# The order of the loads and of every engine's queue at the two ends of a hand-ordered kernel, laid out anew

## The chip, the cores and the metric

One core of a Trainium2 chip. The metric is the time of one execution in microseconds of device time, lower is better. The kernel has one launch; its inputs lie in device memory.

## What is computed

Two gated residual steps on `x` of shape (8, 256, 1024), float32, with a context of the same shape:

```python
x = x + tanh(g_xattn) * autocorrelation(layernorm(x), ctx, ctx)
x = x + tanh(g_ffn) * ffn(layernorm(x), W, b, A, B, probs)

# autocorrelation, H = 8 heads, per batch, head and channel, along the 256 rows:
corr = ifft(fft(q) * conj(fft(k))).real
w, idx = top_k(corr, 11); w = softmax(w)
out[pos] = sum_i w[i] * v[min(idx[i] + pos, L - 1)]

# ffn: a 1024 x 1024 linear layer and 16 low-rank experts
out = x @ W.T + b + einsum("bser,e,eor->bso", einsum("bsd,erd->bser", x, A), probs, B)
```

## The kernel before

**Attention in 16 units.** A batch entry `b` (8 of them) is cut into two units of 512 channels, `u = 2b, 2b + 1`. The Fourier transforms are matrix products with cosine and sine tables. A unit passes through these helpers, each a few instructions on one engine:

- queries: ScalarE's `row_sums(b)` and `row_squares(b)` make the statistics of an entry, GpSimd's `query_scales(b)` the scale and shift, ScalarE's `normalize_queries(u)` the rows, `fold_queries(u)` (GpSimd) sums and differences, TensorE's `query_spectra(u)` the transform.
- values: `fold_values(u)`, ScalarE's `round_values(u)`, `rest_of_values(u)` (the part lost in rounding), TensorE's `even_values(u)` and `odd_values(u)` into the one tile `vo_ps`, which `copy_even_values(u)` and `copy_odd_values(u)` (ScalarE) empty in turn.
- scores: VectorE's `score_products(u)`, `score_sums(u)`, TensorE's `scores(u)`, ScalarE's `copy_scores(u)`, VectorE's `unfold_scores(u)`, `first_tops(u)` and `last_tops(u)` (the 11 largest), ScalarE's `top_softmax(u)` and `all_exps(u)`, VectorE's `choose(u)`, GpSimd's `fold_weights(u)`.
- output: TensorE's `turn_weights(u)` (transposes), ScalarE's `copy_weights(u)`, `even_weights(u)`, `even_products(u)` (VectorE), `odd_weights(u)`, `odd_products(u)`, `product_sums(u)` (GpSimd, or VectorE for units 0, 14 and 15), `outputs(u)` into `vo_ps`, VectorE's `add_outputs(u)` onto the rows of x.

**The FFN in 16 row tiles `j`** of 128 rows; two tiles belong to a batch entry, whose two units must be done first. `output_sums(b)`, `output_squares(b)` (ScalarE) and `row_scales(b)` (GpSimd) give the statistics; for the last entry VectorE's `layer_stats` and `last_scales` do so. Then `normalize_rows(j)` (ScalarE), `turn_rows(j)` (eight transposes), `round_rows(j)` (ScalarE), `rest_of_rows(j)` (VectorE), `ffn_rounded(j)` (32 products, line 352) and `ffn_rest(j)` (16, line 359) into the one tile `fo_ps`, `gated_bias(j)` (GpSimd), `add_ffn(j)` (VectorE, line 985), and the store. `ffn_rounded(j)` waits until `add_ffn(j - 1)` has read `fo_ps` and until the weights are ready.

**Weights.** W comes in 8 parts `k`, each prepared in two halves, `n = 2k, 2k + 1`: TensorE's `prepare_weights(n)` forms the experts' product of A and B in a bank of `fo_ps`, VectorE's adds it to W, ScalarE's rounds (`w_hi`), GpSimd's takes the rest (`w_lo`). TensorE may do half `n` once VectorE has read half `n - 2`. A lies in the rooms of `xhat` and `gbias`: the bias is loaded, and the first row tile normalized, only after all 16 products. The first `normalize_rows(0)` waits for the bias.

**What sets the order.** Each engine's queue is written out by hand, the helpers as calls one after another, and each waits in place on semaphores. The middle of each queue is a loop over units `k`. TensorE's loop step is: `even_weights(k)`, `turn_rows(k-3)`, `even_values(k+2)`, `odd_weights(k)`, `query_spectra(k+2)`, `odd_values(k+2)`, `ffn_rounded(k-3)`, `scores(k+2)`, `outputs(k)`, `turn_weights(k+1)`, `ffn_rest(k-3)`. All large transfers are issued by SyncE's queue, in the order of its code; `load_queries(b)` waits until the queries of entry `b - 1` have been normalized, since there is one tile for them, and `load_values(b)` until both units' values of `b - 1` have been folded. What follows a waiting load in that queue waits too. Before the first real products TensorE runs 26 products on zeros.

## Time and profile before

| | |
|---|---|
| time, median of 3 runs | 521.5 us (518.92 to 522.24) |
| the profiled execution | 522.07 us |
| its span, first to last instruction | 520.3 us |
| TensorE busy | 484.6 us (93%) |
| VectorE busy | 388.6 us (75%) |
| GpSimd busy | 312.7 us (60%) |
| ScalarE busy | 292.5 us (56%) |
| granted TensorE clock, mean | 0.968 of full |
| memory traffic | 37.36 MB read, 8.39 MB written |

Times within the execution count from the span's start. Busy time is that of an engine's own instructions; "idle before" an instruction is the time that its engine stood still ahead of it, with the instruction or transfer that ended the wait. The granted clock is the share of full speed (2.4 GHz) that TensorE had.

### The profile page before, as it was taken

How to read it: one execution, taken by the hardware profiler on the slowest of the kernel's cores; microseconds unless marked ns; L12 is line 12 of the kernel's file. 1: busy time of each engine (PE TensorE's matmuls, PEld its weight loads, DVE VectorE, ACT ScalarE, POOL GpSimd, SP SyncE). 2: the span in 40 equal slices, each digit the busy share in tenths (PEclk: the TensorE clock that was granted, in tenths of full speed). 3: DMA queues.
4: the chain of work that ended last, by engine and by line, in shares of the span. 5: the costliest groups of instructions: out<-in, count | busy, mean ns of one | idle time of the engine just before them, and what ended most of it. 6: DMA issues, size and time to landing. Idle time of an engine off the chain costs nothing.

```text
span 520.3 us, 5956 instructions
## 1 busy us (share of the span) xinstructions
PE 484.6 (93%) x1914; PEld 325.0 (62%) x1914; DVE 388.6 (75%) x705; ACT 292.5 (56%) x592; POOL 312.7 (60%) x244
## 2 busy tenths in 40 slices
PE   8796976979799999999999999999999999999696
PEld 3453443444476767676777777767767677667574
DVE  1797699697889788887979796969797866748210
ACT  3449737576963885497639672966484525520200
POOL 1163848796989586858685968687867454120400
PEclk9999699899899999999999999999999999999699
DMA  7991023005300432043204320423020200100101
GB/s 255 407 414 66 0 81 122 0 1 203 122 0 1 162 122 81 0 159 125 82 1 140 144 82 1 150 79 135 1 81 1 81 10 32 42 27 14 42 40 41
DMA packets 11087, 46.13 MB, mean 89 GB/s; under 512 B 1712, under 2 KB 1712, under 8 KB 9136
## 3 DMA queue, kind: packets, MB, share of 16 engines
q1 hardware_dynamic: 10496, 45.75, 24.2%
q8 instruction: 15, 0.25, 0.2%
q14 instruction: 16, 0.13, 0.1%
q10 hardware_dynamic: 560, 0.00, 0.1%
HBM read 37.36 MB, written 8.39 MB: 88 GB/s over the span
## 4 chain that ended last, share of the span: by engine, by line
PE 73%; ACT 2%; POOL 2%; DVE 1%; DMA 1%; issue 1%; SPq 0%; POOLq 0%; DVEq 0%; ACTq 0%
PE fo_ps L352 24%; PE fo_ps L359 11%; PE vo_ps L331 4%; PE vo_ps L332 4%; PE tq_ps L264 4%; PE tq_ps L305 4%; PE tq_ps L339 3%; PE xw_ps L320 2%; PE xw_ps L319 2%; PE xw_ps L314 2%; PE xw_ps L324 2%; PE xw_ps L325 2%; DMA gbias<-in_b 1%; PE vo_ps L294 1%; PE vo_ps L293 1%
## 5 line engine op out<-in xcount | busy, mean ns | idle before, releaser
L352 PE MATMUL fo_ps<-w_hi,xT_r 128*128 128x512 f32 x256 | 83.4, 407 | 2.7 <-ACT xT_r L655 2.2
L352 PE MATMUL fo_ps<-w_lo_r,xT_r 128*128 128x512 f32 x256 | 81.6, 400 | 0.0
L1224 POOL TENSOR_TENSOR prob<-left 128x512 f32<-128x512 f32 x32 | 40.1, 1274 | 53.7 <-DVE left L920 53.7
L359 PE MATMUL fo_ps<-w_hi,xT_r 128*128 128x512 f32 x256 | 64.8, 405 | 0.0
L352 PEld LDWEIGHTS fo_ps<-w_hi,xT_r 128*128 128x128 f32 x256 | 48.7, 192 | 16.5 <-ACT xT_r L655 3.4
L352 PEld LDWEIGHTS fo_ps<-w_lo_r,xT_r 128*128 128x128 f32 x256 | 49.1, 192 | 12.1
L359 PEld LDWEIGHTS fo_ps<-w_hi,xT_r 128*128 128x128 f32 x256 | 47.3, 188 | 12.3 <-issue 1.9
L1207 POOL TENSOR_TENSOR KV_r<-KV,KV_r 128x1024 fp32r<-128x1024 f32 x15 | 35.8, 2388 | 30.6 <-ACT KV_r L572 30.6
L1230 POOL TENSOR_TENSOR WX<-WX 128x1024 f32<-128x1024 f32 x13 | 31.3, 2408 | 33.2 <-DVE WX L938 33.2
L624 ACT ACTIVATE WX<-xw_ps,pairs 128x1024 f32<-128x1024 f32 x16 | 17.8, 1113 | 42.3 <-PE xw_ps L314 42.3
L655 ACT ACTIVATE xT_r<-tq_ps 128x1024 fp32r<-128x1024 f32 x16 | 16.4, 1027 | 44.6 <-PE tq_ps L339 38.4
L331 PE MATMUL vo_ps<-WX,inv 128*128 128x512 f32 x64 | 33.9, 612 | 6.8 <-POOL WX L1231 4.1
L1213 POOL TENSOR_TENSOR xr<-xr,gbias 128x1024 f32<-128x1024 f32 x16 | 38.0, 2378 | 3.2 <-ACT xhat L648 3.2
L985 DVE TENSOR_TENSOR xr<-xr,fo_ps 128x1024 f32<-128x1024 f32 x16 | 19.4, 1213 | 24.8 <-PE fo_ps L359 24.8
L592 ACT ACTIVATE corr<-tq_ps 128x512 f32<-128x512 f32 x16 | 9.5, 595 | 48.5 <-PE tq_ps L305 48.5
L890 DVE TENSOR_TENSOR corr<-corr,tq_ps 128x512 f32<-128x512 f32 x16 | 11.0, 686 | 34.2 <-ACT corr L592 34.2
L929 DVE TENSOR_TENSOR WX<-xw_ps,V 128x1024 f32<-128x1024 f32 x16 | 19.6, 1224 | 20.3 <-PE xw_ps L320 10.4
L332 PE MATMUL vo_ps<-WX,inv 128*128 128x512 f32 x64 | 33.6, 607 | 0.0
L305 PEld LDWEIGHTS tq_ps<-inv,QX 128*128 128x128 f32 x256 | 30.8, 192 | 4.4 <-DVE QX L885 2.0
L305 PE MATMUL tq_ps<-inv,QX 128*128 128x128 f32 x256 | 31.4, 276 | 0.4 <-DVE QX L885 0.3
L1231 POOL TENSOR_TENSOR WX<-WX 128x1024 f32<-128x1024 f32 x13 | 31.8, 2443 | 0.0
L648 ACT ACTIVATE xhat<-xr,shift,rstd 128x1024 f32<-128x1024 f32 x16 | 19.7, 1234 | 18.5 <-POOL shift L1182 17.1
(134 smaller groups left out, 1199.8 us busy)
## 6 DMA issues: line engine op xcount, KB each, us to landing
vt<-in_ctx SPq DMA_DIRECT2D x8, 1024.0 KB, 6.8
xr<-in_x SPq DMA_DIRECT2D x16, 512.0 KB, 4.1
out<-xr SPq DMA_DIRECT2D x16, 512.0 KB, 2.9
xq_sb<-in_xq SPq DMA_DIRECT2D x7, 1024.0 KB, 6.2
vl<-in_v_last SPq DMA_DIRECT2D x8, 512.0 KB, 4.3
w_lo<-in_W SPq DMA_DIRECT2D x8, 512.0 KB, 15.7
xq_sb<-in_xq SPq DMA_DIRECT2D x2, 512.0 KB, 6.3
xr<-in_B SPq DMA_DIRECT2D x1, 1024.0 KB, 12.8
```

The source lines that it names most:

```text
L264: mm(tq_ps[:, n, :], tab[:, c:c + P], src[:, :], start=True, stop=True).then_inc(q_full, 1)
L305: last = mm(tq_ps[:, n, cols], QX[:, plane, cols], inv[:, c:c + P], start=True, stop=True)
L331: mm(vo_ps[:, n, :], inv[:, c0:c0 + P], WX[:, p0, :], start=True, stop=False)
L332: last = mm(vo_ps[:, n, :], inv[:, c1:c1 + P], WX[:, p1, :], start=False, stop=True)
L352: mm(fo_ps[:, q, :], xT_hi[:, k, :], wt[:, k, q * HALF:(q + 1) * HALF], start=(k == 0 and wt is w_hi), stop=False)
L359: last = mm(fo_ps[:, q, :], xT_lo[:, k, :], w_hi[:, k, q * HALF:(q + 1) * HALF], start=False, stop=(k == KD - 1))
L648: nc.scalar.activation(xhat[:, :], x_tile(b, r), ACT.Identity, bias=shift[1][:, b, r:r + 1], scale=rstd[1][:, b, r:r + 1]).then_inc(xhat_d ...
L1207: ptt(KV_r[:, 0::2, :], KV[:, 0::2, :], KV_r[:, 1::2, :].bitcast(F32), ALU.subtract).then_inc(kv_lo, 1)
L1213: ptt(x_tile(j // 2, j % 2), x_tile(j // 2, j % 2), gbias[:, :], ALU.add).then_inc(gb_added, 1)
L1224: ptt(prob[:, :, f * P:(f + 1) * P], left[:, :, 0:P], left[:, :, P:L], op).then_inc(fold_step, 1)
L1230: ptt(WX[:, 0:4:2, :], WX[:, 0:4:2, :], WX[:, 1:4:2, :], ALU.add).then_inc(p2s_done, 1)
L1231: ptt(WX[:, 4:8:2, :], WX[:, 4:8:2, :], WX[:, 5:8:2, :], ALU.subtract).then_inc(p2s_done, 1)
```

## The change

Only the order of calls in the five queues changes. No helper changes, none is added or dropped, and no size, tile or semaphore differs.

- **Loads.** The queries of entry 1 are loaded between W's parts 3 and 4, its values ahead of the row tiles of x of entries 0 and 1. `load_queries(3)` and `load_queries(4)` move one place ahead; `load_values(6)` ahead of `load_queries(6)`; `load_queries(7)` behind `store(6)` and `load_values(7)`.
- **The front**, all engines: the preparations of the weights are taken later and more evenly, units 1 to 4 earlier. `turn_rows(0)` goes ahead of `turn_weights(3)`.
- **The loop of TensorE** starts one unit earlier, with `ffn_rounded` ahead of `odd_values`. VectorE's loop has `last_tops` ahead of `odd_products`. ScalarE's loop is written out unit by unit, with the statistics at other places.
- **The end**: `outputs(15)` goes ahead of `ffn_rounded(13)`, and units 13 to 15 are finished between earlier row tiles.

```diff
             sp.dma_start(inv[:, :], inverse).then_inc(ld_inv, 16)
-            for k in range(2, KD):
+            for k in range(2, 4):
                 sp.dma_start(W_sum[:, k, :], W[k * P:(k + 1) * P]).then_inc(ld_W[k], 16)
+            load_queries(1)
+            for k in range(4, KD):
+                sp.dma_start(W_sum[:, k, :], W[k * P:(k + 1) * P]).then_inc(ld_W[k], 16)
+            load_values(1)
             first_rows(0)
             first_rows(1)
-            load_queries(1)
-            load_values(1)
             load_queries(2)
             load_values(2)
+            load_queries(3)
             after_weights(2)
-            load_queries(3)
             load_values(3)
+            load_queries(4)
             store(0)
-            load_queries(4)
             load_values(4)
...
```

TensorE:

```diff
             prepare_weights(0)
+            prepare_weights(1)
             odd_values(0, ve_evac, 1)
-            prepare_weights(1)
             scores(0, qp_done, 2)
             prepare_weights(2)
+            query_spectra(1, corr_done, 2)
+            even_values(1, vo_evac, 1)
             prepare_weights(3)
+            scores(1, qp_done, 4)
+            odd_values(1, ve_evac, 2)
             prepare_weights(4)
-            even_values(1, vo_evac, 1)
-            query_spectra(1, corr_done, 2)
+            turn_weights(0)
             prepare_weights(5)
-            odd_values(1, ve_evac, 2)
+            even_weights(0, wf_done, 1)
             prepare_weights(6)
-            prepare_weights(7)
-            scores(1, qp_done, 4)
-            prepare_weights(8)
-            turn_weights(0)
-            even_weights(0, wf_done, 1)
-            prepare_weights(9)
-            prepare_weights(10)
             odd_weights(0, p2e_done, 2)
...
             odd_weights(2, p2e_done, 6)
+            query_spectra(4, corr_done, 8)
             even_values(4, vo_evac, 4)
+            odd_values(4, ve_evac, 5)
             prepare_weights(14)
             prepare_weights(15)
-            query_spectra(4, corr_done, 8)
-            odd_values(4, ve_evac, 5)
             outputs(2, vo_evac, 5)
             scores(4, qp_done, 10)
+            turn_rows(0, corr_done, 10)
             turn_weights(3, p2o_done, 6)
             even_weights(3, wf_done, 4)
-            turn_rows(0, corr_done, 10)
             even_values(5, x1_step, 9)
+            query_spectra(5, ft_lo, 1)
             odd_weights(3, p2e_done, 8)
-            query_spectra(5, ft_lo, 1)
+            ffn_rounded(0)
             odd_values(5, ve_evac, 6)
-            ffn_rounded(0)
...
                 query_spectra(k + 2, ft_lo, k - 2)
+                ffn_rounded(k - 3)
                 odd_values(k + 2, ve_evac, k + 3)
-                ffn_rounded(k - 3)
...
             ffn_rounded(12)
-            outputs(14, vo_evac, 16)
-            turn_weights(15, p2o_done, 30)
+            odd_weights(15, p2e_done, 32)
             turn_rows(13, ft_lo, 13)
-            even_weights(15, wf_done, 16)
             ffn_rest(12)
-            odd_weights(15, p2e_done, 32)
+            outputs(15, x1_step, 45)
             ffn_rounded(13)
-            outputs(15, x1_step, 45)
             ffn_rest(13)
```

ScalarE, the front in its new order from the first normalization on (added and kept lines alike):

```
normalize_queries(0), round_table, round_values(0), normalize_queries(1), copy_even_values(0),
prepare(0), copy_odd_values(0), copy_scores(0), round_values(1), row_sums(1), copy_even_values(1),
top_softmax(0), row_squares(1), all_exps(0), copy_scores(1), normalize_queries(2), double_last(1),
copy_odd_values(1), prepare(1), copy_weights(0), prepare(2, 3, 4), round_values(2), top_softmax(1),
constant_term(0), normalize_queries(3), all_exps(1), copy_even_values(2), prepare(5), row_sums(2),
copy_weights(1), row_squares(2), ...
all_exps(3), round_values(5), normalize_rows(0), prepare(12), copy_scores(4), prepare(13, 14),
row_sums(3), round_rows(0), copy_weights(3), prepare(15), row_squares(3), ...
```

VectorE, the front likewise:

```diff
             prepare_weights(0)
             fold_values(1)
+            unfold_scores(0)
+            first_tops(0)
             prepare_weights(1)
-            prepare_weights(2)
-            unfold_scores(0)
-            prepare_weights(3)
-            first_tops(0)
-            prepare_weights(4)
-            last_tops(0)
-            prepare_weights(5)
             score_products(1)
             score_sums(1)
-            prepare_weights(6)
+            last_tops(0)
+            prepare_weights(2)
             choose(0)
...
```

## Rows read from the trace of the kernel before

**Rows 1.** The page, parts 1 and 2: totals, and the transfer rate in 40 slices of 13 us.

```profile
PE 484.6 (93%) x1914; PEld 325.0 (62%) x1914; DVE 388.6 (75%) x705; ACT 292.5 (56%) x592; POOL 312.7 (60%) x244
...
GB/s 255 407 414 66 0 81 122 0 1 203 122 0 1 162 122 81 0 159 125 82 1 140 144 82 1 150 79 135 1 81 1 81 10 32 42 27 14 42 40 41
```

**Rows 2.** Busy us by stretch: length, PE, PEld, DVE, ACT, POOL, clock, DMA share, GB/s.

```profile
190.02:216.62 26.60, 26.60 (x115) 18.80 (x115) 22.33 (x42) 15.60 (x33) 19.85 (x16) 1.00 0.19 73
...
17.75:145.45 127.70, 107.54 (x349) 59.45 (x350) 105.90 (x205) 84.35 (x180) 86.83 (x72) 0.92 0.34 129
...
442.69:515.50 72.81, 66.55 (x259) 48.13 (x257) 31.86 (x42) 14.58 (x28) 10.43 (x7) 0.93 0.07 29
```

**Rows 3.** TensorE's timeline, front: start, us, line, operation, idle before and releaser.

```profile
51.76 1.97 PE L314 MATMUL xw_ps<-tab,prob 128*128 128x128 f32 x8 [3.83 <-POOL prob L1224]
...
90.18 1.22 PE L331 MATMUL vo_ps<-WX,inv 128*128 128x512 f32 x2 [4.08 <-POOL WX L1231]
...
134.42 1.12 PE L319 MATMUL xw_ps<-WX,tab 128*128 128x512 f32 x2 [2.81 <-ACT WX L624]
...
145.44 0.63 PE L352 MATMUL fo_ps<-w_hi,xT_r 128*128 128x512 f32 x2
```

**Rows 4.** TensorE's timeline, end: first products of row tile 10, transposes of tile 14.

```profile
410.18 1.03 PE L352 MATMUL fo_ps<-w_hi,xT_r 128*128 128x512 f32 x2
...
484.77 1.97 PE L339 MATMUL tq_ps<-tab,xhat 128*128 128x128 f32 x8 [3.21 <-ACT xhat L648]
```

**Rows 5.** SyncE's queue, timeline: the issue of the second entry's queries.

```profile
24.05 0.33 SPq L168 DMA_DIRECT2D xq_sb<-in_xq  x1
```

**Rows 6.** ScalarE's timeline: `row_sums(1)`, first and last part of softmax of unit 0.

```profile
38.66 1.06 ACT L528 ACTIVATE scrap<-xq_sb 128x1024 bf16<-128x1024 f32 x1 [1.95 <-DMA xq_sb<-in_xq]
...
43.45 0.19 ACT L598 ACTIVATE heads<-top 128x4 f32<-128x4 f32 x1
...
46.09 1.70 ACT L617 ACTIVATE prob<-corr,heads 128x256 f32<-128x256 f32 x4
```

**Rows 7.** VectorE's timeline, front: products of unit 0 and what follows; tops of unit 0.

```profile
22.65 1.23 DVE L879 TENSOR_TENSOR QX<-tq_ps,V 128x1024 f32<-128x1024 f32 x1 [1.86 <-ACT V L580]
...
26.25 0.74 DVE L870 SCALAR_TENSOR_TENSOR w_lo<-w_lo,pairs,fo_ps 128x512 f32<-128x512 f32 x1
...
32.93 1.40 DVE L900 MAX8 top<-corr 128x8 f32<-128x256 f32 x4
...
37.40 0.73 DVE L870 SCALAR_TENSOR_TENSOR w_lo<-w_lo,pairs,fo_ps 128x512 f32<-128x512 f32 x1
```

**Rows 8.** The page, part 5: GpSimd's `fold_weights` and first half of `product_sums`.

```profile
L1224 POOL TENSOR_TENSOR prob<-left 128x512 f32<-128x512 f32 x32 | 40.1, 1274 | 53.7 <-DVE left L920 53.7
...
L1230 POOL TENSOR_TENSOR WX<-WX 128x1024 f32<-128x1024 f32 x13 | 31.3, 2408 | 33.2 <-DVE WX L938 33.2
```

**Rows 9.** The chain of waits in order of time: start, us, what.

```profile
121.58 6.72 DMA gbias<-in_b
...
199.32 7.46 PE fo_ps L352 x32
...
212.01 0.87 PE xw_ps L314 x8
...
212.88 3.73 PE fo_ps L359 x16
...
487.85 10.44 PE fo_ps L352 x32
```

**Rows 10.** GpSimd's timeline: a product sum beside the next group's VectorE instruction.

```profile
149.30 2.86 POOL L1231 TENSOR_TENSOR WX<-WX 128x1024 f32<-128x1024 f32 x1
```

**Rows 11.** VectorE's timeline: the sum beside it, `add_ffn(9)`, the last unit's `add_outputs`.

```profile
149.81 2.90 DVE L885 TENSOR_TENSOR QX<-QX 128x512 f32<-128x512 f32 x1
...
408.04 1.21 DVE L985 TENSOR_TENSOR xr<-xr,fo_ps 128x1024 f32<-128x1024 f32 x1
...
477.87 1.22 DVE L953 TENSOR_TENSOR xr<-xr,vo_ps 128x1024 f32<-128x1024 f32 x1 [1.79 <-PE vo_ps L332]
```

## The prediction: what the new order gives at each end

> **What bounds the kernel now.** I read the page's totals first: TensorE is busy 484.6 of 520.3 us [rows 1]. Then the busy time by stretch [rows 2]: a steady period of 26.6 us (one unit of attention and one row tile of the FFN) is filled completely, at full clock. The loss lies at the two ends. From 17.75 to 145.45 TensorE is busy 107.5 of 127.7 us at a granted clock of 0.92: 20.2 us idle and about 0.08 x 127.7 = 10 us of slow clock. From 442.69 to 515.50 it is busy 66.6 of 72.8 us at 0.93: 6.3 idle and 5.1 slow. So some 30 us can be won in front and 11 at the end, none in the middle, and an order can lose what it likes there. Third, TensorE's timeline and the chain of waits, for where the stalls lie: 3.8 us ahead of the first transposed weights at 51.76, 4.1 ahead of `outputs(1)` at 90.18, 2.8 ahead of `even_weights(3)` at 134.42 [rows 3], and at the end 3.2 ahead of `turn_rows(14)` and 1.1 behind it [rows 4, 9].
>
> **The change, part by part.** The instructions stay the same; only their order moves. I follow the new order by hand on each queue with the durations of before; the times below are estimates of that kind, on the clock of before.
>
> *The second entry's queries.* Before, SP issued them at 24.05, behind all of W and x [rows 5], and ScalarE, which has `row_sums(1)` ahead of `top_softmax(0)`, idled 1.95 us and began at 38.66; softmax began at 43.45, the exponentials ended at 47.8, 4.3 us later [rows 6]. Now the load stands behind W's part 3 and waits for `normalize_queries(1)`. ScalarE does that before `copy_even_values(0)`, once the first fold has ended at 17.6, so SP issues at 19.3. Ahead lie 8.0 MB by the sizes in the code, of which 0.255 x 13 + 0.407 x 6.3 = 5.9 MB have moved [rows 1]; 2.1 MB and its own 1.05 MB at 0.41 MB/us land it at 27, not at 38.6. W's parts 4 to 7 stand behind that wait and land by 32; part 4 is first read after 70. The queue is never dry, so moving the bytes costs nothing. The values wait for `fold_values(1)` (29.4), as before, and land at 36 ahead of x, first used at 65.
>
> *The first unit's chain.* Up to `scores(0)` at 26.4 nothing changes. VectorE now takes `unfold_scores(0)` and `first_tops(0)` (4.5 us, 32.93 to 37.40 before [rows 7]) straight after `fold_values(1)`, at 29.35: 2.3 us earlier, three preparations being moved behind. `scores(1)` starts at 39.9: `copy_even_values(1)` ends at 36.1 and the products and sums take 3.6 us (22.65 to 26.25 [rows 7]). ScalarE: `row_sums(1)` 30.4, copy, softmax at 36.1, squares, exponentials to 42.9; `choose(0)` to 44.1, `fold_weights(0)` 2.5 us [rows 8] to 46.7. `turn_weights(0)` thus comes at 46.7 against 51.76: 5.1 us earlier, but with four preparations (6.9 us of TensorE) still to do. They go into waits further on.
>
> *Units 1 to 3.* The same walk gives `outputs(0)` at 61.2. `outputs(1)` waits for GpSimd's `product_sums(1)`: VectorE has `odd_products(1)` done at 76.6, and two instructions of 2.41 us [rows 8] bring it to 81.5 (before 90.18). `scores(3)` is at 95.3. `odd_values(4)` waits for `copy_even_values(4)` (ve_evac) until 104.65, takes 1.4, and the last two preparations (1.72 each) end at 109.5. On ScalarE the new order puts `row_sums(2)` ahead of `copy_weights(1)`: its load leaves when `normalize_queries(3)` is done (56.8) and lands at 63, so the queue stands still from 59.8. Behind it only `copy_weights(1)` is urgent, and that waits for `turn_weights(1)` at 65.6: free, with 0.3 us to spare.
>
> *The bias.* It goes into the room of A, so it still waits for the last preparation. Before it was issued at 121.58 and landed at 128.3 [rows 9]; now 11 us earlier, landing at 117.3. Behind this wait on ScalarE stand `copy_scores(4)`, `row_sums(3)` and `copy_weights(3)`, and on TensorE everything behind `turn_rows(0)`, which is now ahead of `turn_weights(3)`. ScalarE scales the bias and normalizes (1.1 + 1.2) to 119.6, then one preparation, `copy_scores(4)`, two more, `row_sums(3)`, `round_rows(0)` and `copy_weights(3)`: 0.5 + 0.5 + 1.0 + 2.4 + 0.9 + 1.1 = 6.4, to 126.0. TensorE had ended `scores(4)` at 115.2 and has 1.8 us of transposes for it (0.87 each for rows and weights): idle 4.4 us ahead of `turn_rows(0)` and 4.7 ahead of `even_weights(3)` (126.1, before 134.42). Weights, values, spectra and odd weights (1.7 + 1.9 + 1.7 + 1.7) follow. `ffn_rounded(0)` starts at 133.2, before at 145.44 [rows 3], with `odd_values(5)` (1.4) left over: 10.9 us won, and 11.3 one period later. I take 11.3.
>
> What the walk leaves out: first, the clock. After the 3.8 us stall the eight transposes took 1.97 us, where eight take 0.87 at full speed [rows 3, 9]: half the clock. The two stalls at 115 to 126 will do the same. `even_weights(3)` and what follows it until the array is fast cost 2.5 us more; part of the first slow stretch lies in idle time. Second, VectorE and GpSimd collide: a `score_sums` half of 0.7 us took 2.90 while GpSimd's 2.86 us sum ran [rows 10, 11]. In the new front `choose(0)` and `product_sums(0)` fall on GpSimd's preparations (128x512, 1.27 us by the row of that size [rows 8]) and are on the chain: 0.75 us each, about half an instruction, 1.5 together. Bounds: nothing, and 2.2 each as in that row. The front's sum: 11.3 - 2.5 - 1.5 = 7.3 us; from 3 (clock 5, collisions 4) to 11.
>
> The page "SBUF — State Buffer" of the Trainium skill (SBUF: two separate sides) calls the ports that the two engines share an exclusive lock, held for the whole instruction. The trace agrees: VectorE's 2.90 us end at 152.71, 0.55 after GpSimd's sum. By that rule the two collisions cost up to a whole preparation each, 2.5 us, and the sum below would be 14.0 instead of 15.0; it speaks against short VectorE sums where GpSimd runs without a break.
>
> *The middle.* In the loop `ffn_rounded` now comes before `odd_values`. FFN then needs fo_ps 1.4 us earlier. Before, one period already had it so: FFN went on at 410.18 without a gap, `add_ffn` having ended at 409.25 [rows 4, 11]: 0.9 us to spare. `outputs` follows `odd_values` by only the 1.8 us of `scores`, and ScalarE's copy takes 1.0. `last_tops` ahead of `odd_products` delays GpSimd's product sums by 1.8 us; it idled 33.2 us ahead of 13 of them, 2.6 each [rows 8]. So zero; up to 0.5 us a period, 3 in all, if ScalarE's squares are late.
>
> *The end.* Before, `outputs(15)` stood behind `ffn_rounded(13)` and only 3.7 us of FFN covered the chain from its adds (477.87 [rows 11]) over statistics, scales and `normalize_rows(14)` to `turn_rows(14)` at 484.77; then slow clock: eight transposes in 1.97 us instead of 0.87, and `ffn_rounded(14)` in 10.44 us instead of 7.46 ([rows 4, 9]). Now `outputs(15)` stands ahead of `ffn_rounded(13)`; 7.46 + 3.73 = 11.2 us [rows 9] cover a chain of 6.9. Walking on from the last common point (`turn_weights(13)`, end at 399.1): 0.35 of waiting for `copy_weights(13)`, 0.35 at `even_weights(15)`, 0.25 at `outputs(15)`, 1.1 at each of the last two tiles, last matmul at 507.8 instead of 515.5. Checked by its terms: 3.2 idle, 1.1 + 3.0 clock, and about 0.4 elsewhere make 7.7. Lower bound 4, if `product_sums(15)` comes late and the wait moves to `outputs(15)`.
>
> Sum: 7.3 + 7.7 = 15.0 us. The profiled execution took 522.07 (span 520.3 and 1.8 around it), which gives 507.1; it lies 0.6 above the median of the three runs (521.5), which gives 506.5.
>
> **Rivals.**
> *A, only the end is won.* The two waits around 115 to 126 grow: everything there hangs on the bias, and ScalarE has `row_sums(3)` (2.4 us) and `round_rows(0)` before `copy_weights(3)`. If collisions, clock and this queue eat the front, 8 us are left: 514 (511 to 518). For it speaks that 9 us of new idle stand in one place; against it that the bias itself is 11 us earlier.
> *B, the full walk.* No collision, clock lost only in idle time: 19 us, 502.5 (499 to 502). For it: before, the losses in front already include such collisions.
> *C, no change.* The order only moves stalls: preparations done later push the bias and the first FFN back to 145. It would need the last preparation at 120.7 as before, though TensorE reaches it with less idle time: 521. Against it: the preparations' chain has 10 us of play.
> *D, slower.* In the loop `copy_odd_values` misses `outputs` because ScalarE's statistics (4.8 us in one period of two) now stand between the even copy and it. The work between is 8 to 11.6 us, the time for it 11.7. It decides from 2.9 us a period on: over the loop's 7 periods that eats the 15 us and 5 more, 527. The walk has the fullest period (both output statistics and `normalize_queries(9)`) just fit, done 0.2 us before `odd_values` is.
>
> **How the numbers follow.** Forecast (502 to 511) 0.60; A 0.20; B or better 0.09; C 0.07; D 0.04. The range leaves out half of B, part of A's upper end, C and D: 499 to 515. A change of 1% is about what a measurement of this kernel tells from none: below 516.3 lie the forecast, B and most of A, 0.86; within 1% C and the rest of A, 0.10; slower 0.04.
>
> **What would show it.** Queries of the second entry issued near 19 and `row_sums(1)` near 30; `turn_weights(0)` near 47; `outputs(1)` near 82 (81 to 85); bias issued at 110 to 113; `ffn_rounded(0)` at 133 to 138; periods of 26.6 us without a stall; no stall above 1.2 us after 480 and the last tiles at clock 1.00. It would be wrong if the bias were issued after 117, if TensorE idled in the loop, or if the wait ahead of `turn_rows(14)` only moved to `outputs(15)`.

## The result, and the profile after

The changed kernel takes 511.63 us, median of four runs (510.78 to 512.31), against 520.32 us before (four runs, 518.92 to 522.24). The ratio is 0.9835, with a 95% interval of 0.9814 to 0.9857: 8.7 us faster. The forecast was 506.5 with a range of 499 to 515, so the time lies inside the range and 5 us above the forecast. Of the 15.0 us that were forecast, 8.7 came.

The profiled executions differ by 520.3 - 510.5 = 9.8 us of span. I split them at two instructions that both kernels have, by TensorE's instructions in the chain of waits ("before" and "after" are the times at which each stretch ends):

| stretch | before | after | won | forecast |
|---|---|---|---|---|
| front, up to `scores(5)` | 153.07 | 149.21 | 3.9 | 7.3 |
| middle, to the end of `turn_weights(13)` | 399.1 | 395.8 | -0.6 | 0 |
| from there to the last product | 515.5 | 505.72 | 6.5 | 7.7 |

Totals of the changed kernel, parts 1 and 2 of its page, as in [rows 1]:

```profile
PE 480.0 (94%) x1914; PEld 322.2 (63%) x1914; DVE 406.1 (80%) x705; ACT 293.4 (57%) x592; POOL 324.7 (64%) x244
...
GB/s 252 408 379 124 82 0 125 43 40 247 1 0 20 146 121 86 0 83 156 134 1 84 21 268 1 82 2 247 42 31 53 53 31 42 0 42 42 42 41 42
```

TensorE does 4.6 us less (slow clock that is gone), while VectorE's busy time rose from 388.6 to 406.1 us for the same instructions. That rise was not forecast; the last section takes it up.

Busy time by stretch, columns as in [rows 2] (length, PE, PEld, DVE, ACT, POOL, clock, DMA share, GB/s):

```profile
17.73:140.20 122.47, 104.82 (x343) 58.35 (x344) 105.18 (x209) 83.81 (x180) 85.32 (x71) 0.93 0.36 135
...
110.00:140.00 30.00, 22.23 (x75) 13.55 (x74) 22.42 (x53) 24.96 (x60) 23.52 (x22) 0.83 0.30 106
...
193.00:219.60 26.60, 26.60 (x115) 18.81 (x114) 24.09 (x42) 16.70 (x24) 20.03 (x15) 1.00 0.11 40
...
395.80:505.72 109.92, 106.58 (x450) 77.68 (x448) 64.16 (x99) 33.49 (x65) 33.17 (x23) 1.00 0.09 34
```

The period in the middle is full, 26.60 of 26.60 us. The end runs at clock 1.00. The front is still the poor part: between 110 and 140 us TensorE stands idle for 7.8 us and has a clock of 0.83.

TensorE's timeline in the front (start, us, idle before and what ended it), to set beside [rows 3]:

```profile
28.05 2.02 PE L307 MATMUL tq_ps<-inv,QX 128*128 128x128 f32 x16
...
41.53 2.85 PE L307 MATMUL tq_ps<-inv,QX 128*128 128x128 f32 x16 [1.94 <-DVE QX L923]
...
48.98 1.09 PE L316 MATMUL xw_ps<-tab,prob 128*128 128x128 f32 x8 [0.69 <-POOL prob L1306]
...
84.62 1.12 PE L333 MATMUL vo_ps<-WX,inv 128*128 128x512 f32 x2 [0.65 <-POOL WX L1313]
...
126.59 1.94 PE L341 MATMUL tq_ps<-tab,xhat 128*128 128x128 f32 x8 [6.56 <-DVE corr L930]
...
131.44 2.08 PE L321 MATMUL xw_ps<-WX,tab 128*128 128x512 f32 x2 [1.20 <-ACT WX L615]
...
139.79 1.04 PE L354 MATMUL fo_ps<-w_hi,xT_r 128*128 128x512 f32 x2
```

The transposed weights of unit 0 come at 48.98 (forecast 46.7, before 51.76), `outputs(1)` at 84.62 (81.5, before 90.18). Then one stall of 6.56 us stands ahead of `turn_rows(0)` at 126.59, which was forecast at 119.6. After it the eight transposes take 1.94 us, and `even_weights(3)` 2.08 us for products that took 1.12 before: half the clock.

The loads did what was forecast. SyncE's queue issues the second entry's queries at 19.27 (forecast 19.3, before 24.05 [rows 5]), ScalarE begins `row_sums(1)` on them at 32.00 without waiting for them, and softmax of unit 0 at 37.66, not at 43.45 [rows 6]. The forecast had 30.4 and 36.1; both come 1.6 us late, by a slow start (half clock for some 3 us from 19 us on) that experiment 6 takes out (30.51 and 36.16 there):

```profile
19.27 0.33 SPq L168 DMA_DIRECT2D xq_sb<-in_xq  x1
...
32.00 1.04 ACT L519 ACTIVATE scrap<-xq_sb 128x1024 bf16<-128x1024 f32 x1
...
37.66 0.20 ACT L589 ACTIVATE heads<-top 128x4 f32<-128x4 f32 x1
```

The end in TensorE's timeline, where [rows 4] had the 3.21 us stall and the transposes of 1.97 us:

```profile
463.89 1.12 PE L333 MATMUL vo_ps<-WX,inv 128*128 128x512 f32 x2 [0.43 <-DVE WX L983]
...
478.64 1.03 PE L341 MATMUL tq_ps<-tab,xhat 128*128 128x128 f32 x8
...
480.79 0.73 PE L354 MATMUL fo_ps<-w_hi,xT_r 128*128 128x512 f32 x2 [1.11 <-ACT xT_r L646]
...
494.24 0.73 PE L354 MATMUL fo_ps<-w_hi,xT_r 128*128 128x512 f32 x2 [1.11 <-ACT xT_r L646]
```

`outputs(15)` waits 0.43 us, the transposes of row tile 14 at 478.64 wait for nothing, and the last two tiles wait 1.11 us each, as forecast (0.25 and 1.1).

### The profile page after: what moved, and what is told of

It reads as the page before. It is cut to its first block, busy times and chain, and to the rows that moved or that the text cites. A ratio compares the mean times of both kernels' runs of the same rounds, so it can differ in the third digit from the quotient of the medians.

```text
span 510.5 us, 5956 instructions
## 1 busy us (share of the span) xinstructions
PE 480.0 (94%) x1914; PEld 322.2 (63%) x1914; DVE 406.1 (80%) x705; ACT 293.4 (57%) x592; POOL 324.7 (64%) x244
## 4 chain that ended last, share of the span: by engine, by line
PE 76%; POOL 7%; DVE 6%; ACT 5%; DMA 3%; issue 3%; SPq 0%; ACTq 0%; DVEq 0%; POOLq 0%
PE fo_ps L354 22%; PE fo_ps L361 10%; PE vo_ps L333 5%; PE vo_ps L334 5%; PE tq_ps L266 5%; PE tq_ps L307 4%; PE xw_ps L316 3%; PE xw_ps L321 3%; PE xw_ps L326 2%; PE xw_ps L327 2%; PE xw_ps L322 2%; PE tq_ps L341 2%; PE fo_ps L255 2%; DMA pairs<-in_g_ffn 1%; POOL KV_r L1289 1%
## 5 line engine op out<-in xcount | busy, mean ns | idle before, releaser
L354 PE MATMUL fo_ps<-w_lo_r,xT_r 128*128 128x512 f32 x256 | 80.4, 395 | 0.0
L1312 POOL TENSOR_TENSOR WX<-WX 128x1024 f32<-128x1024 f32 x13 | 31.3, 2408 | 41.7 <-DVE WX L976 41.7
L1313 POOL TENSOR_TENSOR WX<-WX 128x1024 f32<-128x1024 f32 x13 | 35.8, 2752 | 0.0
L333 PE MATMUL vo_ps<-WX,inv 128*128 128x512 f32 x64 | 33.0, 597 | 1.5 <-DVE WX L983 0.8
L923 DVE TENSOR_TENSOR QX<-QX 128x512 f32<-128x512 f32 x16 | 33.0, 2064 | 0.0
L334 PE MATMUL vo_ps<-WX,inv 128*128 128x512 f32 x64 | 32.7, 592 | 0.0
L577 ACT ACTIVATE V<-vo_ps 128x1024 f32<-128x1024 f32 x16 | 16.2, 1015 | 25.2 <-PE vo_ps L296 25.2
L571 ACT ACTIVATE V<-vo_ps 128x1024 f32<-128x1024 f32 x16 | 16.3, 1021 | 22.2 <-PE vo_ps L284 22.0
```

Of the source, the lines that this page charges most:

```text
L333: mm(vo_ps[:, n, :], inv[:, c0:c0 + P], WX[:, p0, :], start=True, stop=False)
L334: last = mm(vo_ps[:, n, :], inv[:, c1:c1 + P], WX[:, p1, :], start=False, stop=True)
L354: mm(fo_ps[:, q, :], xT_hi[:, k, :], wt[:, k, q * HALF:(q + 1) * HALF], start=(k == 0 and wt is w_hi), stop=False)
L923: tt(QX[:, 2, :], QX[:, 2, :], QX[:, 3, :], ALU.subtract).then_inc(qs_done, 1)
L1312: ptt(WX[:, 0:4:2, :], WX[:, 0:4:2, :], WX[:, 1:4:2, :], ALU.add).then_inc(p2s_done, 1)
L1313: ptt(WX[:, 4:8:2, :], WX[:, 4:8:2, :], WX[:, 5:8:2, :], ALU.subtract).then_inc(p2s_done, 1)
```

## The experiments

"Ratio" is against the kernel before on the same chip, with its 95% interval; its median in these comparisons was 519.1 to 520.3 us. Times in the front are read in one profiled execution each. A gain against the changed kernel is the difference of two medians that were not taken side by side; through the ratios the same gains come out up to 0.6 us larger or smaller, so differences of that size are not shown.

### 1. The loads alone put back

```diff
             for k in range(2, 4):
                 sp.dma_start(W_sum[:, k, :], W[k * P:(k + 1) * P]).then_inc(ld_W[k], 16)
-            load_queries(1)
...
-            load_values(1)
             first_rows(0)
             first_rows(1)
+            load_queries(1)
+            load_values(1)
```

> The changed kernel with the second entry's queries and values loaded at their old place, behind all of W and the row tiles of x. Theory (the load is what lets the first unit's softmax start early): ScalarE's row_sums(1) starts at 38 to 39 us instead of 32.0 and blocks copy_even_values(1), which stands behind it, to 41; everything behind is 4 to 5 us later, 515.5 to 516.5 us against 511.6. Rival (the load was hidden, the order of the queues alone gives the gain): row_sums(1) starts late, but ffn_rounded(0) keeps its place at 140 within 1 us, 511 to 512.5 us.

Measured: 516.56 us, ratio 0.992 [0.989, 0.9949]. The early load is worth 516.56 - 511.63 = 4.9 us (4.4 by the ratios), as the theory said. `row_sums(1)` starts at 38.43 and `ffn_rounded(0)` at 143.84 instead of 139.79, which rules the rival out. TensorE's timeline shows where it is lost: the order is now made for early queries, and `scores(1)` waits for them.

```profile
45.44 3.78 PE L307 MATMUL tq_ps<-inv,QX 128*128 128x128 f32 x16 [7.31 <-DVE QX L923]
```

### 2. `outputs(15)` put back behind `ffn_rounded(13)`

```diff
-            outputs(15, x1_step, 45)
             ffn_rounded(13)
+            outputs(15, x1_step, 45)
```

(and VectorE's `add_outputs(15)` back behind `rest_of_rows(13)`)

> The changed kernel with two pairs of calls swapped back: outputs(15) behind ffn_rounded(13) on TensorE, add_outputs(15) behind rest_of_rows(13) on VectorE. Theory (the end's gain is the cover of the last entry's statistics by ffn_rounded(13)): a stall of 3 us ahead of turn_rows(14) and slow clock behind it, some 4 us, come back: 517.5 to 518.5 us against 511.6, the stretch from turn_weights(13) to the last matmul 116 instead of 109.9. Rival (the gain at the end is the sum of many small moves of units 13 to 15): at most 2 us, 512 to 514.

Measured: 518.0 us, ratio 0.9958 [0.9936, 0.9981]: 6.4 us more than the changed kernel, as much as the end had won. TensorE's timeline has the stall of before again, and the slow transposes and products behind it:

```profile
481.98 1.97 PE L341 MATMUL tq_ps<-tab,xhat 128*128 128x128 f32 x8 [3.20 <-ACT xhat L639]
...
485.06 1.22 PE L354 MATMUL fo_ps<-w_hi,xT_r 128*128 128x512 f32 x2 [1.11 <-ACT xT_r L646]
```

The stretch from `turn_weights(13)` to the last product takes 116.9 us (116 expected). The two swaps together carry nearly the whole gain of the end; they were not separated.

### 3. The scores of unit 4 copied ahead of the first normalization

```diff
+            copy_scores(4)
             normalize_rows(0)
             prepare_weights(12)
-            copy_scores(4)
```

> The changed kernel with ScalarE's copy_scores(4) ahead of normalize_rows(0). Tests the wait that the prediction overlooked: turn_rows(0) needs unfold_scores(4), which needs copy_scores(4), which stood behind the bias. Theory A (that wait alone is worth its 2.6 us): turn_rows(0) starts at 124.1 instead of 126.6 and the time falls by 2.6 to 509. Theory B (behind it stands ScalarE's own row of row_sums(3), round_rows(0) and copy_weights(3)): turn_rows(0) starts at 124.1, but even_weights(3) only at 130.0 instead of 131.4; 510.2, a gain of 1.4.

Measured: 509.45 us, ratio 0.9796 [0.9765, 0.9828], 2.2 us less than the changed kernel. The releaser changes from VectorE's correction to ScalarE's row tile:

```profile
122.48 1.97 PE L341 MATMUL tq_ps<-tab,xhat 128*128 128x128 f32 x8 [3.84 <-ACT xhat L639]
...
128.18 1.52 PE L321 MATMUL xw_ps<-WX,tab 128*128 128x512 f32 x2 [2.35 <-ACT WX L615]
```

So TensorE did wait for `copy_scores(4)` and `unfold_scores(4)`, which stood behind the bias. What is left is the wait for the bias itself. The 2.2 us lie between the two theories. This execution began without the slow start (`scores(0)` at 26.83, not 28.05), so its times are best set beside those of experiment 6: `turn_rows(0)` comes 2.4 us earlier (124.88), `even_weights(3)` and `scores(5)` 1.5 us (129.73, 147.35), which is theory B's 1.4.

### 4. The bias scaled later

```diff
                 if j == 0:
-                    scale_bias()
                     act.wait_ge(prep_full, 2 * KD)
...
             row_squares(3)
             double_last(3)
+            scale_bias()
```

> The changed kernel with the scaling of the bias moved out of normalize_rows(0), behind double_last(3) on ScalarE; normalize_rows(0) then waits only for the last preparation. Theory (what stands behind the bias is the front's largest remaining loss): normalize_rows(0) runs at 119.1 instead of 122.8, turn_rows(0) at 122.7, even_weights(3) at 126.6 instead of 131.4; with less slow clock the time falls by 5 to 6 us, to 506. Rival (units, not the bias, hold the front: fold_weights(3) ends at 124.2 and w_lo is complete only near 134): ffn_rounded(0) moves from 140.4 to 138 at best, a gain of 2, 509.5.

Measured: 507.21 us, ratio 0.9746 [0.9715, 0.9776], 4.4 us less. The stall is 3.42 us instead of 6.56, and `even_weights(3)` behind it comes at full clock, 1.13 us. What ends the stall is still VectorE's correction, now behind its `add_outputs(2)`, which ran from 119.55 to 122.09:

```profile
123.55 1.66 PE L341 MATMUL tq_ps<-tab,xhat 128*128 128x128 f32 x8 [3.42 <-DVE corr L930]
...
128.12 1.13 PE L321 MATMUL xw_ps<-WX,tab 128*128 128x512 f32 x2 [1.20 <-ACT WX L615]
```

### 5. The loop with `odd_values` ahead of `ffn_rounded` again

```diff
-                ffn_rounded(k - 3)
                 odd_values(k + 2, ve_evac, k + 3)
+                ffn_rounded(k - 3)
```

> The changed kernel with TensorE's loop in its old order, odd_values(k + 2) ahead of ffn_rounded(k - 3). Theory (the middle is filled by TensorE alone and its order is worth nothing): periods of 26.6 us, 511 to 512.5 us as the changed kernel (511.6). Rival (the new order of the loop gives ScalarE and VectorE air and saves stalls): stalls of TensorE in the loop, over 1 us in all, and over 513.

Measured: 511.93 us, ratio 0.9839 [0.9809, 0.9868]: as the changed kernel. TensorE waits 0.92 us at 167.96 and 0.25 us at 195.05 in the loop, for `copy_even_values`, where the changed kernel waits only 0.23 us in the whole loop. With 1.17 us of stalls the rival's first sign did appear, its time (over 513) did not. This move is worth at most about 1 us, less than these runs can tell.

### 6. Two more rounds of products on zeros at the start (30 products for 26)

```diff
-EARLY = 13
+EARLY = 15
```

> The changed kernel with 30 products on zeros ahead of the first real ones instead of 26 (0.43 us each), so that TensorE idles 1.4 us instead of 3.1 before query_spectra(0). In some profiles so far (the changed kernel's, e4_bias_later's) the clock fell to half at 19 us for some 3 us, in the others it did not. Theory (the fall comes from that idle stretch): full clock from 17 to 24 us, scores(0) at 26.4 instead of 28.05, median 0.5 to 1.5 us below 511.6. Rival (it comes from elsewhere, or its 1.6 us are regained behind): as 511.6 within 0.4.

Measured: 510.05 us, ratio 0.9813 [0.979, 0.9835], 1.6 us less. Busy time in the first stretch, the changed kernel first, this one second:

```profile
16.00:24.00 8.00, 6.27 (x15) 3.76 (x16) 4.48 (x6) 4.04 (x6) 2.52 (x2) 0.79 1.03 413
```

```profile
16.00:24.00 8.00, 7.16 (x20) 3.35 (x19) 6.88 (x8) 4.20 (x6) 3.04 (x2) 1.00 1.03 412
```

The granted clock is 1.00 there instead of 0.79, and `scores(0)` starts at 26.73, not 28.05. The changed kernel's profiled execution had stood idle for 3.14 us ahead of its first real products, this one for 0.49. The kernel before stood idle for 2.81 us there and kept its clock, so at this place the stall lies at the edge: of the kernels with 26 products, the profiles of the changed kernel and of experiments 4, 5 and 9 show the fall, those of experiments 1 to 3 do not. The gain of 1.6 us is therefore one of a place that goes either way, and the difference of the medians can be less in other runs: it is 1.1 us by the ratios, whose intervals overlap (0.979 to 0.9835 here, 0.9814 to 0.9857 for the changed kernel).

### 7. All of these together

Experiments 3, 4 and 6, and on ScalarE the last preparations, `round_rows(0)` and `copy_weights(3)` ahead of `row_sums(3)`:

```diff
-            row_sums(3)
-            round_rows(0)
-            copy_weights(3)
             prepare_weights(15)
+            round_rows(0)
+            copy_weights(3)
+            row_sums(3)
```

> The changed kernel with copy_scores(4) ahead of normalize_rows(0), the bias scaled behind double_last(3), prepare_weights(15), round_rows(0) and copy_weights(3) ahead of row_sums(3) on ScalarE, and 30 products on zeros. Theory (three waits in one chain): even_weights(3) at 125 and ffn_rounded(0) at 133, where the last w_lo is ready, instead of 140.4; 504.5 to 505.5 us. Rival (e4_bias_later took all there is): 506.5 to 507.5.

Measured: 507.09 us, ratio 0.976 [0.9737, 0.9784]: no better than experiment 4 alone, so the expected sum failed. TensorE still waits for VectorE's correction (behind `add_outputs(2)`, as in experiment 4), and half the clock follows, now in `even_weights(3)`. The 1.5 us that the full clock at the start had given are lost there: `scores(5)` comes at 143.83, in experiment 4 at 144.07.

```profile
122.02 1.06 PE L341 MATMUL tq_ps<-tab,xhat 128*128 128x128 f32 x8 [3.42 <-DVE corr L930]
...
125.88 2.08 PE L321 MATMUL xw_ps<-WX,tab 128*128 128x512 f32 x2 [1.20 <-ACT WX L615]
```

### 8. The kernel before, with the bias scaled later

```diff
             row_squares(3)
             prepare_weights(14)
+            scale_bias()
```

(and taken out of `normalize_rows`, as in experiment 4)

> The kernel before with the bias scaled behind prepare_weights(14) instead of inside normalize_rows(0). Theory (before, TensorE's scores(4) ended at 130.4 and held the next copy as long as the bias did; the bias wait came onto the critical path only with the new order): even_weights(3) stays at 134.4 within 0.5 us, the time within 0.5 us of the kernel before. Rival (3 us of waiting for the bias on ScalarE cost 3 us there too): 3 us faster, 517.

Measured: 520.51 us, ratio 1.002 [1.0003, 1.0036]. The same move that brings 4.4 us in the new order brings nothing in the old. There `copy_scores(4)`, which stands behind the bias in ScalarE's queue, now waits for TensorE's `scores(4)` instead, and `even_weights(3)` behind it stands still for 2.77 us, before 2.81:

```profile
129.37 0.60 ACT L592 ACTIVATE corr<-tq_ps 128x512 f32<-128x512 f32 x1 [3.99 <-PE tq_ps L305]
```

`turn_rows(0)` itself stood behind `turn_weights(3)` and `even_weights(3)` and had time to wait. The wait for the bias was made critical by the change.

### 9. The last maxima put back behind the odd products

```diff
-                last_tops(k)
                 odd_products(k - 1)
+                last_tops(k)
```

> The changed kernel with one edit in VectorE's order in the loop: the last parts' maxima (last_tops) stand again behind the odd products, as in the kernel before. In the changed kernel's trace the second half of the query scores' sums took 2064 ns on average against 886 ns before, each time beside a long operation of GpSimd. Theory: this is a collision that the new order makes, hidden because TensorE is full there. With the old order the mean falls to some 0.9 us, VectorE's busy time falls by some 15 us, and the time stays that of the changed kernel, 511.6 us, within 1 us. Rival: the collisions delay something that TensorE waits for, and the time falls by more than 1 us, to 510.5 or less; or the maxima then come too late for ScalarE, and it rises by more than 1 us.

Measured: 512.16 us, ratio 0.9837 [0.9804, 0.987]: no difference to the changed kernel. Groups of VectorE by line (busy us, mean ns), the second half of the score sums, changed kernel first:

```profile
L923 DVE TENSOR_TENSOR QX<-QX 128x512 f32<-128x512 f32 x16 | 33.0, 2064 | 0.0
```

```profile
L923 DVE TENSOR_TENSOR QX<-QX 128x512 f32<-128x512 f32 x16 | 21.9, 1372 | 0.0
```

The mean falls to 1372 ns, not to 0.9 us. The edit reaches only the loop, units 7 to 11, and the five sums that follow it there are all free again; five more, in steps that the change wrote out by hand, still collide, two of them (units 13 and 14) behind the same pair of calls in its new order, and one (unit 5) that collided before as well [rows 11]:

```profile
227.35 0.68 DVE L923 TENSOR_TENSOR QX<-QX 128x512 f32<-128x512 f32 x1
...
359.74 2.89 DVE L923 TENSOR_TENSOR QX<-QX 128x512 f32<-128x512 f32 x1
```

Against the forecast of 15 us, VectorE's busy time fell by 7.9 (406.1 to 398.2). For these five collisions it holds that they are hidden, since the time does not move; the other five were not taken out.

### 10. The kernel before, with the new loads alone

```diff
-            for k in range(2, KD):
+            for k in range(2, 4):
                 sp.dma_start(W_sum[:, k, :], W[k * P:(k + 1) * P]).then_inc(ld_W[k], 16)
+            load_queries(1)
+            for k in range(4, KD):
+                sp.dma_start(W_sum[:, k, :], W[k * P:(k + 1) * P]).then_inc(ld_W[k], 16)
+            load_values(1)
             first_rows(0)
             first_rows(1)
-            load_queries(1)
-            load_values(1)
```

> The kernel before with one part of the change alone: the head of SyncE's queue, with the second entry's queries between the parts of W and its values ahead of two tiles of x. Every engine's own order stays. Theory: the old orders were made for late queries, so scores(1) can't move up; what moves is row_sums(1) on ScalarE (38.66 us before) to some 36.7 us and with it turn_weights(0) (51.76 us) to some 49.7 us, 2 us earlier. The time is 518 us, 2 us under that of before. Rival 1: later waits of the front swallow it, and the time is that of before, 520 us, within 1 us. Rival 2: the load alone is worth what its removal cost the changed kernel, 4 to 5 us, and the time is 515.5 to 516.5 us.

Measured: 516.69 us, ratio 0.9932 [0.9911, 0.9953]: 3.4 us faster than before in the medians, between the two theories. Its TensorE timeline:

```profile
49.56 1.09 PE L316 MATMUL xw_ps<-tab,prob 128*128 128x128 f32 x8 [1.77 <-POOL prob L1226]
...
64.03 1.13 PE L333 MATMUL vo_ps<-WX,inv 128*128 128x512 f32 x2 [1.49 <-DVE WX L947]
```

`turn_weights(0)` came 2.2 us earlier, as expected. But the stall is now 1.77 us instead of 3.83, and the clock does not fall: the transposes take 1.09 us and not 1.97 [rows 3], and `outputs(0)` stands at 64.03 against 69.79, 5.8 us earlier. The expectation left out those 3.6 us of slow clock. The 5.8 us are still there at `scores(5)` (147.10 against 152.91 in the timeline). The medians show less, 3.4 us: the profiled execution here (515.3 us) is the shortest of its seven, that of before (522.07) near the longest of its own. The likely reason is that the slow clock of before is not there in full in every execution: its runs above 521 us have a mean granted clock of 0.968, those below 520 us one of 0.974 to 0.977. Their profiles were not taken.

### 11. The combined kernel, its idle time filled

```diff
+            def fill(n):
+                pe.wait_ge(prep_sum, 2 * KD)
+                for _ in range(n):
+                    mm(fo_ps[:, 0, :], tab[:, 0:P], tab[:, 0:512], start=True, stop=True)
...
+            fill(3)
             turn_rows(0, corr_done, 10)
             turn_weights(3, p2o_done, 6)
+            fill(1)
             even_weights(3, wf_done, 4)
```

(each `mm` is two products in the trace, so the four are eight by the count that has 26 at the start)

> The combined kernel (scores copied first, bias loaded later, 15 products early, and the few orders moved with them: 507.1 us) with four filler products of TensorE: three ahead of turn_rows(0), one ahead of even_weights(3), where TensorE stood idle for 3.42 and 1.20 us and where products of 128x128 then took twice as long until about 130 us. The fillers' results are used by nothing. Theory: the idle time made the clock fall there, so with the fillers the granted clock is 1.00 between 110 and 140 us, even_weights(3) takes its usual time, and the time falls by some 2.4 us to 504.7 us. Rival: what binds there is VectorE's add_outputs(2) and unfold(4) up to 121 us and the last low part of the weights at 132.7 us; then the clock is full, and the time stays at 507 us, within 0.7 us.

Measured: 504.74 us (504.74 to 504.76 in four runs), ratio 0.9705 [0.968, 0.973]: 2.35 us less than experiment 7, as expected, and the fastest of all. Busy time between 110 and 140 us, experiment 7 first, this one second, then this one's timeline:

```profile
110.00:140.00 30.00, 25.38 (x90) 15.64 (x89) 25.59 (x54) 27.13 (x64) 24.32 (x23) 0.89 0.30 106
```

```profile
110.00:140.00 30.00, 28.37 (x107) 17.07 (x106) 27.16 (x54) 27.03 (x64) 26.95 (x24) 1.00 0.30 106
```

```profile
125.21 1.12 PE L326 MATMUL xw_ps<-WX,tab 128*128 128x512 f32 x2 [0.38 <-ACT WX L622]
...
132.87 0.71 PE L359 MATMUL fo_ps<-w_hi,xT_r 128*128 128x512 f32 x2 [0.40 <-POOL w_lo_r L1307]
```

The clock is 1.00 instead of 0.89, and `even_weights(3)` takes 1.12 us instead of 2.08. `turn_rows(0)` stands at 122.03, as in experiment 7: the fillers cost nothing, because TensorE would have waited. The bound that the rival named is seen, but at 0.40 us only (the last low part of the weights, `w_lo_r`).

### 12. Four more moves on top

```diff
             choose(3)
+            unfold_scores(4)
             add_outputs(2)
-            unfold_scores(4)
...
+            odd_values(5, ve_evac, 6)
             ffn_rounded(0)
-            odd_values(5, ve_evac, 6)
```

(and GpSimd's `fold_weights(3)` and `fold_queries(5)` earlier. The move of `odd_values(5)` is one in TensorE's queue; the expectation calls it ScalarE's.)

> The filled kernel above with four moves of order besides: VectorE unfolds the scores of entry 4 ahead of adding the outputs of entry 2, GpSimd folds the weights of entry 3 and the queries of entry 5 earlier, and ScalarE makes entry 5's odd values ahead of rounding the first hidden tile. Theory: in the combined kernel's trace turn_rows(0) waits for VectorE's correction, which stands behind the adding of outputs that ended at 120.56 us, so this wait becomes 1 to 2 us shorter, and the time is about 1 us under the filled kernel's, some 503.7 us. Rival: what is added behind these moves (the outputs of entry 2, later by 2.5 us) is waited for as long, and the time is the filled kernel's within 0.7 us.

Measured: 507.25 us, ratio 0.9762 [0.9737, 0.9786]: 2.5 us slower than experiment 11, which neither side expected. `turn_rows(0)` did come without a wait, 1.06 us earlier (120.97), but the last move put a new stall there:

```profile
120.97 1.04 PE L346 MATMUL tq_ps<-tab,xhat 128*128 128x128 f32 x8
...
135.23 0.47 PE L299 MATMUL vo_ps<-KV_r,vtab_hi 128*128 128x512 f32 x1 [2.26 <-ACT V L578]
...
136.70 0.63 PE L359 MATMUL fo_ps<-w_hi,xT_r 128*128 128x512 f32 x2
```

`odd_values(5)` waits 2.26 us for ScalarE to empty the tile of the even values, and `ffn_rounded(0)` behind it starts at 136.70 instead of 132.87. In the order that the change made, the 7.5 us of FFN cover just this wait. The four moves were not tried one by one.

## Why the prediction was right, and where it fell short

**The loads: right.** Issue at 19.27 for 19.3; `turn_weights(0)` 47.5 in experiment 6 for 46.7. Taking them back costs 4.9 us.

**The front's walk: right up to the third unit.** Experiment 6 is the changed kernel without the slow start. Against the walk it is late by 0.3 at `scores(0)`, 0.8 at `turn_weights(0)`, 1.3 at `outputs(0)` and 1.6 at `outputs(1)` (83.12 for 81.5). The collisions were forecast at 1.5 us. In the changed kernel's own profile both are seen. VectorE's `choose(0)` runs beside GpSimd's preparation:

```profile
44.38 1.96 DVE L958 SCALAR_TENSOR_TENSOR left<-left,prob 128x1024 f32<-128x1024 f32 x1 [0.52 <-ACT prob L608]
...
43.98 1.28 POOL L1300 TENSOR_TENSOR w_lo_r<-w_lo,w_hi 128x512 fp32r<-128x512 f32 x1
```

It takes 1.96 us, where the same instruction took 1.2 us on average before: 0.7 us are lost, the half instruction that was taken, and not a whole one. `product_sums(0)` loses 0.5 us: its first half takes 1.71 us, where 1.23 is usual:

```profile
61.08 1.71 DVE L982 TENSOR_TENSOR WX<-WX 128x1024 f32<-128x1024 f32 x1
```

A third was not forecast: `choose(2)` takes 2.09 us at 90.82. From `outputs(1)` to `odd_values(4)` 2 us more are lost (108.23 for 104.65). In that stretch TensorE waits four times, 0.5 to 1.2 us each; the walk names only the last of these waits.

**The failed step: "then one preparation, `copy_scores(4)`, ..." and `turn_rows(0)` at 119.6.** The prediction let `turn_rows(0)` go as soon as its rows were normalized. It also waits until the scores' tile is free (`corr_done` 10), that is for VectorE's `unfold_scores(4)`, which waits for ScalarE's `copy_scores(4)`. The working listed `copy_scores(4)` as queued behind the bias and did not ask who waits for it. The chain of waits shows the whole path:

```profile
115.69 5.95 DMA gbias<-in_b
...
122.78 1.22 ACT xhat L639
...
124.00 0.52 ACT w_hi L498
...
124.53 0.49 ACT corr L583
...
125.04 0.70 DVE corr L928
...
125.76 0.70 DVE corr L930
...
126.59 1.94 PE tq_ps L341 x8
```

Normalization ends at 124.0, the transposes begin at 126.59: 2.6 us for copying and correcting. Experiment 3 takes this path away and gains 2.2 us in the medians, 1.5 between profiles of like start. The other 4.3 us of the 7.0 by which `turn_rows(0)` is late come with the bias, landed at 121.64 for 117.3: the last preparations end 5.3 us later than forecast (114.8 for 109.5), for the waits above and the slow start, while the load itself is 0.8 us shorter than in [rows 9].

**Mis-sized: the clock.** Two slow stretches were forecast at 2.5 us. The one behind `turn_rows(0)` costs 2.35 us by experiment 11, in the combined kernel. The one at the start, 1.6 us by experiment 6, was not in the sum. The front thus gave 3.9 instead of 7.3: 3.4 short, against 1.6 for the slow start and 1.5 to 2.2 for the overlooked wait, 3.1 to 3.8 together. The two were not taken out together, and that the sums meet does not show that the rest was right. Counted from the walk itself (11.3 us, before the 4.0 for clock and collisions), the front is 7.4 short: 1.6 for the slow start, 3.6 for collisions and waits up to `odd_values(4)`, 2.6 for the overlooked wait, less 0.8 for the shorter load, and some 0.4 behind it. The two waits that were forecast there as 4.4 and 4.7 us are 6.56 and 1.20; the slow clock runs where the second should have been, so against the walk it adds little, though a kernel without it is 2.35 us faster.

**The middle: nearly right.** Full periods of 26.6 us; 0.6 us lost, in busy time and not in waits (TensorE stands idle there for 0.2 us, before for 0.3). Rival D, the late copy of odd values, did not happen.

**The end: right in its mechanism, 1.2 us too large.** The stretch took 109.9 us for 108.7. The waits are those of the walk; what was missed is that the first products of the last tiles are slower behind a wait (7.74 us instead of 7.46 for the 32 products, twice), as the last tile of before already had it (7.72 in the chain of waits), and that `outputs(15)` waits 0.43 us for 0.25. For the 0.5 us that are left I have no run. The chain has the first pair of products behind the three other waits (at 397.00, 447.68 and 463.89) at 1.12 us, where 0.86 is usual, 0.8 in all; the walk does not say which it took. Experiment 2 gives the gain back whole.

**The cases.** By the ranges as they were put, 511.6 lies just outside the forecast's own (502 to 511) and at the edge of rival A's (511 to 518), which had a chance of 0.20. Rival A, that only the end is won, named the right place, the queue behind the bias, but the front did give 3.9 us, where A had it give next to nothing. In the total A was the nearer: 8 us and 514, against 8.7 measured, where the forecast had 15.0 and 506.5. The time lies in the stated range because that had room for part of A. Two of the signs that were named failed as well: the bias was to be issued at 110 to 113 and is issued at 115.69, `ffn_rounded(0)` was to start at 133 to 138 and starts at 139.79. Experiment 4 shows that the bias itself was worth 4.4 us there, and experiment 8 that it was worth nothing before.

**What the new front order brought by itself is little.** Before with the new loads alone reaches `scores(5)` at 147.10, the changed kernel at 149.04, and 147.35 without its slow start (experiment 6). So in these profiles the load explains the front's gain, and the reordering of preparations, units and `turn_rows(0)` around it added nothing until the wait for the bias was taken out. Each is one execution, and that of experiment 10 is the shortest of seven, but the medians say the same as an estimate: experiment 10 less the 6.4 us of the end (experiment 2) would be 510.3 us, and the changed kernel takes 511.6. Experiment 4 has `scores(5)` at 144.07, experiment 11 has it at 141.80.

## What to carry to other kernels

When an instruction is moved ahead in a queue, list all that it waits for, and for every wait that stands in another engine's queue behind a slow load, list who waits for the instructions behind it. A load that is needed late must be waited for late: here the scaling of a bias at 121.7 us, which GpSimd first reads at 161.6, cost 4.4 us. A stall can cost more than its length where TensorE's clock falls behind it: shortening one from 3.83 to 1.77 us brought 5.8 us in the profile, and four unused calls of a product in unavoidable idle time brought 2.35.

## What the runs showed of the hardware that was not expected

**The new order makes VectorE and GpSimd collide in the loop.** The second half of the score sums took 886 ns on average before, 2064 ns after. One of them in the changed kernel, with GpSimd's product sum beside it:

```profile
198.56 2.90 DVE L923 TENSOR_TENSOR QX<-QX 128x512 f32<-128x512 f32 x1
...
198.04 2.87 POOL L1313 TENSOR_TENSOR WX<-WX 128x1024 f32<-128x1024 f32 x1
```

VectorE's sum of 0.7 us ends at 201.46, 0.55 us after GpSimd's (200.91), as at 149.81 in the kernel before [rows 10, 11]: it is held up for the whole of the other instruction. The page "SBUF — State Buffer" of the Trainium skill (SBUF: two separate sides) states just that, a lock held for the full instruction, and these rows agree. What the rows add is that the instruction in front grows too: GpSimd's takes 2.84 to 2.88 us in all ten units where VectorE's sum collides, and 2.35 to 2.41 in the three where it does not. Since TensorE was the bound there, five of the ten collisions could be taken out, with 7.9 us of VectorE's busy time, without a measurable gain (experiment 9).

**The clock fell after idle times of unequal length.** At the start it fell after 3.14, 3.55, 2.97 and 3.27 us of idle time, and held after 2.81, 2.78, 2.67, 2.68 and 1.62 us in other executions. Ahead of `scores(1)`, at 40 to 42 us, TensorE stood idle for 1.93 us in experiment 3 and in experiment 6. In the first the transposes behind it took 2.05 us, in the second 2.99, at a granted clock of 0.69 from 39 to 44 us. That fall cost nothing, because TensorE then waited for GpSimd's weights in both, until 47.59 and 47.47. Behind `scores(4)` experiment 4 and experiment 7 both stood idle for 3.42 us; in the first the transposes that followed took 1.66 us and `even_weights(3)` 1.13, in the second 1.06 and 2.08: the slow stretch lay at another place. And the kernel of experiment 11, whose longest idle time in the front is 2.29 us, ran within 0.02 us in four runs, where the other kernels spread over 1.3 to 3.6 us; the four runs of the changed kernel stand in two pairs, 510.8 and 511.0 at a mean clock of 0.986, 512.2 and 512.3 at 0.983. I take the clock as a source of that spread; it was not tested by itself.
